# One PSUM bank moved from the row maxima (three to two) to the spare banks of all other stages (two to three)

## The chip, the cores and the metric

The kernel runs on the 8 cores of one Trainium2 chip. Each core has TensorE (PE, with PEld for its weight loads), VectorE (DVE), ScalarE (ACT), GpSimd (POOL) and SyncE (SP, which issues the DMAs here). The metric is the device time of the slowest core, in microseconds (us). A core has 8 PSUM banks of 128 x 512 float32, and this kernel uses all of them, before and after.

## The reference

The input x is (2, 512, 128), with a condition vector per batch and three positions per token. Four conditioned blocks follow each other. In each, the condition gives shift, scale and gate vectors (`c @ ada + b`). With `H = 16` heads of 8:

```python
# layer 0: rmsnorm, q/k normed and rotated, full attention, SwiGLU of width 341
attn = softmax(einsum('bnhd,bmhd->bhnm', q, k) * scale);  x = x + g_msa * (o @ proj_w.T + proj_b)
x = x + g_mlp * ((silu(h2 @ w1.T) * (h2 @ w3.T)) @ w2.T)
# layer 1: layernorm, causal attention, gelu MLP of width 512
# layer 2: layernorm, grouped attention (4 key heads, 16 query heads), gelu MLP of width 512
# layer 3: no attention: x += gate * (gelu(norm @ ssm_w1 + b1) @ ssm_w2 + b2), then a gelu MLP of width 256
```

Each layer ends with `x + gate * MLP(...)`; the result has the shape of x.

## The kernel before, in words

**Work split.** A core has one batch (cores 0 to 3 the first, 4 to 7 the second) and computes layers 0 and 1 for all 512 tokens of it; layers 2 and 3 it computes for its own 128 tokens alone (for layer 2 the keys and values of all tokens). Nothing is exchanged between cores.

**Jobs, ticks and chains.** A job is the attention of 128 query tokens in a layer: jobs 0 to 3 are layer 0, jobs 4 to 7 layer 1 (causal, so 128, 256, 384 and 512 keys), job 8 is layer 2 for the core's own tokens. A job is a row of ticks: a tick is 4 heads against 128 keys: a score product `st` on PE (L1155, L1160), an exponential on ACT (L713, into `probs`), and a value product `pv` on PE (L1180, into `o_acc`). A chain is a group of token tiles that goes through output projection, norms, MLP and the next layer's projections; chains 2 to 7 feed the jobs of layers 1 and 2, chain 8 ends the kernel.

**Row maxima.** Before a job's ticks, each head needs the maximum of its scores over all keys. PE multiplies 128 queries by all keys into a bank `smax` (L1131; causal jobs add a mask product, L1136), and DVE reduces the bank to one column (`nmax`, L928). After eight heads DVE splits the maxima into two bf16 parts (`max_parts`, L940 and L941), PE turns them (`max_rows`, L1143, into a spare bank), ACT copies them (L730), and SP sends them by DMA into spare rows of the query tile `qx`, so that the score product subtracts the maximum by itself. There are 9 x 16 = 144 maxima, numbered in the order of the plan.

**Banks.** There are `MAX_BANKS` banks for the maxima (`smax`), two for the scores (`st`), one for the output (`o_acc`) and `SPARES` spare ones. Maximum number i goes to bank `i % MAX_BANKS`, and PE waits for the reduction number `i - MAX_BANKS` ahead of it. The spare banks serve 14 kinds of stage (`BANKED`: the copies of keys and queries `rep`, `fold`, `max_rows`, norms' transposes `hT`, `oT`, `v`, `split`, `up`, `down` and others); they are numbered in the order of the plan, 135 in all, use n takes bank `n % SPARES`, and PE waits until use `n - SPARES` has been emptied by ACT or DVE (`wait_free`).

**Order.** A plan written by hand and by tables (`START_AT`, `TICK_AT`, `MAX_AT`, `CHAIN_AT`, `REP_AT`) gives each stage a point; `ORDER` sorts the stages by point and, inside a point, by `rank`. Each engine walks `ORDER` from front to back and issues its part of each stage, so an engine whose instruction waits holds everything behind it. Maxima stand in the plan mostly two to a point, one for each half of the heads, with a tick's score products between them and two value products after them. `HEAT` adds PE products whose result nobody reads behind some stages (L1220, into `st`). `rep` (L1300) copies a layer's keys or queries, in three bf16 parts, to the places of each head; ACT (L759, L761) or DVE (L969) empties its bank.

**Start.** Modulation products (`modcol` L1189, `mods` L1198) and the gates' products (`gates` L1208) borrow the maxima's banks before the first maximum; DVE reads them (L872, L952). The first maximum waits for these reads (`gates_ready`, `mod_step`).

Of the kernel before, what the change touches and what calls it, by code (L numbers as in the profile page):

```python
# [23 lines left out]
B, N, D = 2, 512, 128  # L24
# [46 lines left out]
SSM_BIAS = HB0 + 8  # L71
COL_VECS = HB0 + 11

MAX_BANKS = 3
ST_BANKS = 2
SPARES = 2
NMAX_SLOTS = 4
PROB_SLOTS = 4
MAX_HEADS = 8
# [278 lines left out]
def program(nc, t_in, out):  # L358
# [3 lines left out]
    with ctx:  # L362
# [9 lines left out]
        wada = [sb(f"wada{l}", [128, 6, D]) for l in range(LAYERS)]  # L372
# [9 lines left out]
        cond = sb("cond", [128, 1])  # L382
        cond_t = sb("cond_t", [128, 1])
        cond_half = sb("cond_half", [128, 1])
        cond_silu = sb("cond_silu", [128, 1])
        cond_wide = sb("cond_wide", [128, 2, 128])
        mod = sb("mod", [128, LAYERS, 2, 2])
        mod_scale = sb("mod_scale", [128, LAYERS, 2])
        mod_shift = sb("mod_shift", [128, LAYERS, 2])
        gates = sb("gates", [128, LAYERS, 2, D])  # L390
# [53 lines left out]

        smax = [ctx.enter_context(nc.psum_tensor(f"smax{i}", [128, N], f32)) for i in range(MAX_BANKS)]
        st = [ctx.enter_context(nc.psum_tensor(f"st{i}", [128, N], f32)) for i in range(ST_BANKS)]
# [395 lines left out]
        def _(dve):  # L842
# [26 lines left out]
            def modulations(first, end, count):  # L869

                flat = "p l w c -> p (l w c)"
                nc.vector.tensor_tensor(mod[:, :, :, :].rearrange(flat)[:, 2 * first:2 * end], smax[0][:, 2 * first:2 * end],  # L872
                                        col[:, MODB0 + 2 * first:MODB0 + 2 * end], ALU.add).then_inc(mod_step, 1)
                dve.wait_ge(mod_step, count)
                m = mod[:, :, :, :].rearrange("p l w c -> p (l w) c")[:, first:end, :]
                scales, shifts = [a[:, :, :].rearrange("p l w -> p (l w)")[:, first:end] for a in (mod_scale, mod_shift)]
                nc.vector.scalar_tensor_tensor(scales, m[:, :, 1], 1.0, col[:, NW0 + first:NW0 + end], ALU.add, ALU.mult)
                link(nc.vector.scalar_tensor_tensor(shifts, m[:, :, 1], 1.0, col[:, NB0 + first:NB0 + end], ALU.add, ALU.mult))
                nc.vector.tensor_tensor(shifts, shifts, m[:, :, 0], ALU.add).then_inc(mod_ready, 1)
# [41 lines left out]
            def stage(s):  # L921
                if s[0] == "max":
                    j, h = s[1:]
                    i = MAXES[s[1:]]
                    c = R * (h // PLACES) + h % R
# [4 lines left out]
                elif s[0] == "max_parts":  # L930
                    j, k = s[1:]
# [14 lines left out]
                elif s[0] == "evacuate":  # L946

                    dve.wait_ge(ld_row, 16)
                    for i in range(2):
                        dve.wait_ge(gates_full, i + 1)  # L950
                        g0 = (GATE_ROW0 + 4 * i) * D
                        nc.vector.tensor_tensor(gates[:, 2 * i:2 * i + 2, :, :].rearrange("p l w f -> p (l w f)"), smax[1 + i][:, :],  # L952
                                                row[:, g0:g0 + 4 * D], ALU.add).then_inc(gates_ready, 1)
                    dve.wait_ge(mods_full, 2)
                    modulations(1, 2 * LAYERS, 2)
# [17 lines left out]
                elif s[0] == "norm":  # L973
                    m, l, w = s[1:]
                    t0, n = CHAINS[m]
                    i = m % 2
# [5 lines left out]
                    for t in range(n):  # L982
                        if l == 0:
                            last = nc.vector.tensor_scalar(xn[i][:, t, :], x[:, t0 + t, :], rstd[i][:, t:t + 1], None, ALU.mult)
                        else:
                            last = nc.vector.tensor_scalar(xn[i][:, t, :], x[:, t0 + t, :], mv[i][:, t, 0:1], rstd[i][:, t:t + 1],  # L986
                                                           ALU.subtract, ALU.mult)
                        last.then_inc(xn_ready, 1)
                elif s[0] == "hT" and s[2:] == (2, 0):
# [6 lines left out]
                    for t in range(n):  # L996
                        here, pick = hT[m][:, 128 * t:128 * t + 128], sel[:, t0 + t:t0 + t + 1]
                        if t0 + t == 0:
                            last = nc.vector.tensor_scalar(h_own[:, :], here, pick, None, ALU.mult)
                        else:  # L1000
                            last = nc.vector.scalar_tensor_tensor(h_own[:, :], here, pick, h_own[:, :], ALU.mult, ALU.add)
# [4 lines left out]
                elif s[0] == "qk_scale":  # L1006

                    i = s[1]
# [3 lines left out]
                    w = row[:, QKW0 + D * i:QKW0 + D * i + D].rearrange("p (a c) -> p a c", a=1)  # L1012
# [18 lines left out]
                elif s[0] == "qk_unit":  # L1031

                    i = s[1]
# [6 lines left out]
                    for e in range(2):  # L1040
                        last = nc.vector.tensor_tensor(into[:, :, :, e, :], heads[:, :, :, e, :], wide[:, :, :, e, :], ALU.mult)
                    last.then_inc(qk_ready, 1)
                elif s[0] == "split":
                    m, l = s[1:]
# [4 lines left out]
                elif s[0] == "mid":  # L1049
                    m, l = s[1:]  # L1050
# [33 lines left out]
        def _(pe):  # L1084
# [31 lines left out]
            def stage(s):  # L1116
# [67 lines left out]
                elif s[0] == "modcol":  # L1184
# [1 line left out]
                    pe.wait_ge(ld_ada_first, 16)  # L1186
                    pe.wait_ge(ld_cond, 16)
                    for k in range(2):
                        last = mm(smax[0][:, k:k + 1], wada[0][:, k, :], cond[:, :], start=True, stop=True)  # L1189
                    last.then_inc(mods_full, 1)  # L1190
                elif s[0] == "mods":

                    pe.wait_ge(mod_step, 1)
                    for l in range(LAYERS):
                        pe.wait_ge(ld_ada[l], 16)
                        for k, chunk in enumerate((0, 1, 3, 4)):
                            if l or k >= 2:
                                last = mm(smax[0][:, 4 * l + k:4 * l + k + 1], wada[l][:, chunk, :], (cond_silu if l else cond)[:, :],  # L1198
                                          start=True, stop=True)
                    last.then_inc(mods_full, 1)  # L1200
                elif s[0] == "gates":

                    pe.wait_ge(cond_ready, 1)
                    for l in (2 * s[1], 2 * s[1] + 1):
                        pe.wait_ge(ld_ada[l], 16)
                        for w, chunk in enumerate((2, 5)):
                            c = 2 * D * (l % 2) + D * w
                            last = mm(smax[1 + s[1]][:, c:c + D], cond_wide[:, int(l > 0), :], wada[l][:, chunk, :],  # L1208
                                      start=True, stop=True)
                    last.then_inc(gates_full, 1)  # L1210
                elif s[0] == "heat":
# [195 lines left out]
```

## Time and profile before

| | us |
|---|---|
| median of 3 runs (range) | 230.55 (230.48 to 231.09) |
| profiled execution: its time | 230.86 |
| its span, slowest core | 229.1 |
| spans of the eight cores | 226.4 to 229.1 |
| PE busy | 195.4 (85%) |
| DVE busy | 146.7 (64%) |
| ACT busy | 137.0 (60%) |
| maxima reduced by DVE (L928) | 78.0 in 144 instructions |

How to read the profile: times are from the span's start on the slowest core, core 2. Busy time is counted per engine; PE's includes the time that a product takes to run through, so a busy PE is not one at its peak. A bracket in a row of a timeline is the idle time of the engine just before, with what ended it. In a list of waits, "A <- B" is the time that A stood until B was done. Consecutive equal instructions are merged in a timeline row, with their count behind an x.

### The profile page before, as it was taken

What the parts mean: (1) busy time and instruction counts of PE and PEld (TensorE: products, weight loads), DVE (VectorE), ACT (ScalarE), POOL (GpSimd) and SP (SyncE); (2) the same over time, 40 slices, a digit from 0 to 9 for tenths busy, and PEclk for the clock granted to TensorE, in tenths of its full rate; (3) what the DMA queues carried; (4) which work ended last, traced back from release to release, by engine and by line L of the source; (5) the groups of instructions that cost most, each with busy time, mean ns of one, the idle gap of its engine ahead of it and who ended that gap; (6) DMA issues with size and microseconds to landing.
All of it is one profiled execution on the core that took longest, in us unless ns stands there. A gap on an engine that the chain in (4) does not pass through costs nothing.

```text
span 229.1 us, 6123 instructions; the slowest of 8 cores (226.4 to 229.1 us)
## 1 busy us (share of the span) xinstructions
PE 195.4 (85%) x2388; PEld 131.8 (58%) x2388; DVE 146.7 (64%) x394; ACT 137.0 (60%) x286; POOL 47.5 (21%) x97
## 2 busy tenths in 40 slices
PE   0659998899998999898799899998978889887755
PEld 0559743565655665575577666666746664334633
DVE  3888649989988784445769795782535549702220
ACT  5673573887876666754253666679874551486242
POOL 6564000454401012000041030240332100000120
PEclk9995599999999999999589999999999999999997
DMA  4899621000000000000000000000000000000000
GB/s 89 55 378 269 201 74 33 4 5 1 4 3 1 4 6 4 0 3 0 1 4 1 4 4 4 3 4 3 1 3 0 0 3 0 4 2 3 0 1 11
DMA packets 7326, 6.78 MB, mean 30 GB/s; under 512 B 1837, under 2 KB 6274, under 8 KB 7298
## 3 DMA queue, kind: packets, MB, share of 16 engines
q1 hardware_dynamic: 7298, 6.40, 11.2%
q8 instruction: 19, 0.31, 0.6%
q14 instruction: 9, 0.07, 0.1%
HBM read 5.67 MB, written 0.07 MB: 25 GB/s over the span
## 4 chain that ended last, share of the span: by engine, by line
PE 63%; DVE 13%; ACT 8%; DMA 7%; issue 5%; SPq 2%; POOL 1%; DVEq 0%; ACTq 0%
PE o_acc L1180 12%; PE smax L1131 8%; PE st L1160 8%; DVE nmax L928 7%; PE spare L1300 7%; DMA wada<-in_wada 5%; PE spare L1347 4%; PE st L1220 4%; PE spare L1311 3%; PE spare L1113 3%; PE smax L1198 2%; PE spare L1227 2%; ACT probs L713 2%; DMA qx<-max_rows 2%; PE smax L1136 2%
## 5 line engine op out<-in xcount | busy, mean ns | idle before, releaser
L928 DVE TENSOR_REDUCE nmax<-smax 128x1 f32<-128x512 f32 (+3 forms) x144 | 78.0, 595 | 13.1 <-PE smax L1136 7.1
L713 ACT ACTIVATE probs<-st 128x512 f32<-128x512 f32 x120 | 65.0, 593 | 16.4 <-PE st L1160 11.5
L1131 PE MATMUL smax<-kx,qx 64*128 64x512 bf16 (+3 forms) x144 | 39.3, 353 | 4.4 <-DVE nmax L928 3.8
L1180 PE MATMUL o_acc<-probs,vx 128*9 128x128 f32 x960 | 38.1, 274 | 0.4 <-POOL probs L689 0.4
L1160 PE MATMUL st<-qx,kx 64*128 64x128 bf16 x416 | 31.7, 219 | 1.1 <-ACT probs L713 0.7
L660 POOL TENSOR_TENSOR rstd<-ve,minus_half 128x1 f32<-128x1 f32 (+1 forms) x17 | 10.4, 611 | 94.8 <-DVE ve L896 78.3
L1180 PEld LDWEIGHTS o_acc<-probs,vx 128*9 128x9 f32 x960 | 19.6, 89 | 9.7 <-issue 2.4
L1160 PEld LDWEIGHTS st<-qx,kx 64*128 64x128 bf16 x416 | 20.6, 95 | 7.7 <-ACT probs L713 3.9
L1131 PEld LDWEIGHTS smax<-kx,qx 64*128 64x128 bf16 x144 | 11.8, 93 | 21.1 <-DVE nmax L928 10.2
L759 ACT ACTIVATE kx<-spare,edge 128x512 bf16<-128x512 f32 (+1 forms) x19 | 12.6, 664 | 13.3 <-PE spare L1300 12.8
L1220 PE MATMUL st<-lay_k,ident 128*128 128x256 bf16 x126 | 19.5, 276 | 0.5 <-ACT probs L713 0.5
L1300 PE MATMUL spare<-parts,lay_k 128*128 128x128 bf16 (+2 forms) x114 | 16.6, 277 | 2.1 <-ACT parts L804 1.0
L907 DVE TENSOR_TENSOR x<-spare,x 128x128 f32<-128x128 f32 (+1 forms) x16 | 5.2, 323 | 20.0 <-PE spare L1347 14.4
L689 POOL TENSOR_SCALAR_AFFINE_SELECT probs<-probs 128x512 f32<-128x512 f32 x16 | 9.9, 640 | 37.5 <-ACT probs L713 37.5
L780 ACT ACTIVATE hT<-spare,mod_shift,mod_scale 128x128 f32<-128x128 f32 (+1 forms) x17 | 8.4, 495 | 10.3 <-PE spare L1247 10.3
L1136 PE MATMUL smax<-mask_h,ident_h 64*128 64x128 bf16 x128 | 14.4, 226 | 0.0
L1220 PEld LDWEIGHTS st<-lay_k,ident 128*128 128x128 bf16 x126 | 11.9, 100 | 3.4 <-issue 1.4
L1300 PEld LDWEIGHTS spare<-parts,lay_k 128*128 128x128 bf16 x114 | 8.3, 100 | 7.7 <-issue 1.9
L1247 PE MATMUL spare<-ident,xn 128*128 128x128 f32 x23 | 6.5, 328 | 5.9 <-DVE xn L986 4.8
L1347 PE MATMUL spare<-wdown,hidden 128*128 128x128 f32 (+1 forms) x68 | 10.2, 294 | 1.1 <-ACT hidden L829 0.8
L1136 PEld LDWEIGHTS smax<-mask_h,ident_h 64*128 64x128 bf16 x128 | 9.8, 98 | 1.9
L1062 DVE RECIPROCAL rden<-spare 128x16 f32<-128x16 f32 x9 | 2.3, 251 | 13.0 <-PE spare L1227 13.0
(139 smaller groups left out, 285.8 us busy)
## 6 DMA issues: line engine op xcount, KB each, us to landing
wada<-in_wada SPq DMA_DIRECT2D x3, 384.0 KB, 11.6
row<-in_row_vecs SPq DMA_DIRECT2D x1, 896.0 KB, 10.5
wqkv<-in_wqkv SPq DMA_DIRECT2D x3, 192.0 KB, 8.8
qx<-parts SPq DMA_DIRECT2D x12, 48.0 KB
wup<-in_wup SPq DMA_DIRECT2D x2, 256.0 KB, 7.1
wdown<-in_wdown SPq DMA_DIRECT2D x2, 256.0 KB, 8.3
wup<-in_wup SPq DMA_DIRECT2D x1, 341.0 KB
qx<-max_rows SPq DMA_DIRECT2D x18, 4.0 KB
```

The costliest lines, as they stand in the source:

```text
L660: pool.tensor_tensor(rstd[m % 2][:, 0:n], ve[m % 2][:, 0:n], minus_half[:, 0:n], ALU.pow).then_inc(rstd_ready, 1)
L689: pool.affine_select(out=here, in_=here, compare_op=ALU.is_ge, fill=0.0, base=0, pattern=[[0, R], [1, 128]], channel_multiplier=-1).then_i ...
L713: nc.scalar.activation(probs[:, v % PROB_SLOTS, :], st[v % ST_BANKS][:, :], ACT.Exp, scale=SCALE).then_inc(exp_done, 1)
L759: last = nc.scalar.activation(into, here, ACT.Identity, bias=edge[:, :])
L928: nc.vector.tensor_reduce(nmax[:, n % NMAX_SLOTS, c:c + 1], smax[i % MAX_BANKS][:, 0:max_keys(j)], AX.X, ALU.max, negate=True).then_inc(sm ...
L1131: last = mm(smax[i % MAX_BANKS][:, 0:n], qx[l % 2][rows_, h % PLACES, q_slice(j)], kx[l % 2][rows_, k_place(l, h), 0:n], start=True, stop= ...
L1136: last = mm(smax[i % MAX_BANKS][:, n - 128:n], ident_h[rows_, plane, :], mask_h[rows_, plane, :], start=False, stop=i2 == 1)
L1160: last = mm(st[v % ST_BANKS][:, 128 * r:128 * r + 128], kx[l % 2][rows_, p, 128 * kt:128 * kt + 128], qx[l % 2][rows_, p, q_slice(j)], sta ...
L1180: last = mm(o_acc[VW * r:VW * r + HD + 1, 128 * g:128 * g + 128], vx[l % 2][:, H * kt + R * g + r, :], probs[:, v % PROB_SLOTS, 128 * r:12 ...
L1220: mm(st[v % ST_BANKS][:, 0:256], ident16[:, :], lay["k"][:, 0, 0:2, :].rearrange("k p m -> k (p m)"), start=True, stop=True)
L1300: last = mm(bank(*s)[:, n * a:n * a + n], lay[side][:, part, p if l < 2 or side == "q" else R * p, :], parts[m % 2][:, part, src:src + n], ...
L1347: last = mm(bank(*s)[:, D * t:D * t + D], hidden[m % 2][0:k, i, 128 * t:128 * t + 128], wdown[l][0:k, i, :], start=i == 0, stop=i == HID_T ...
```

## The change

It sets `MAX_BANKS` to 2 and `SPARES` to 3. As the gates' two banks would otherwise be numbers 1 and 2 of the maxima, the gates go to numbers 0 and 1, and the modulation products to the first score bank, `st[0]`. No instruction is added or removed, and the plan stays as it was.

```diff
-MAX_BANKS = 3
+MAX_BANKS = 2
 ST_BANKS = 2
-SPARES = 2
+SPARES = 3
...
-                nc.vector.tensor_tensor(mod[:, :, :, :].rearrange(flat)[:, 2 * first:2 * end], smax[0][:, 2 * first:2 * end],
+                nc.vector.tensor_tensor(mod[:, :, :, :].rearrange(flat)[:, 2 * first:2 * end], st[0][:, 2 * first:2 * end],
...
-                        nc.vector.tensor_tensor(gates[:, 2 * i:2 * i + 2, :, :].rearrange("p l w f -> p (l w f)"), smax[1 + i][:, :],
+                        nc.vector.tensor_tensor(gates[:, 2 * i:2 * i + 2, :, :].rearrange("p l w f -> p (l w f)"), smax[i][:, :],
...
-                        last = mm(smax[0][:, k:k + 1], wada[0][:, k, :], cond[:, :], start=True, stop=True)
+                        last = mm(st[0][:, k:k + 1], wada[0][:, k, :], cond[:, :], start=True, stop=True)
...
-                                last = mm(smax[0][:, 4 * l + k:4 * l + k + 1], wada[l][:, chunk, :], (cond_silu if l else cond)[:, :],
+                                last = mm(st[0][:, 4 * l + k:4 * l + k + 1], wada[l][:, chunk, :], (cond_silu if l else cond)[:, :],
...
-                            last = mm(smax[1 + s[1]][:, c:c + D], cond_wide[:, int(l > 0), :], wada[l][:, chunk, :],
+                            last = mm(smax[s[1]][:, c:c + D], cond_wide[:, int(l > 0), :], wada[l][:, chunk, :],
```

## Rows read from the trace of the kernel before

**Rows 1.** Stages: length, busy (count) of PE, PEld, DVE, ACT, POOL, clock, DMA

```profile
40.00:64.00 24.00, 23.20 (x431) 14.46 (x430) 22.57 (x45) 19.23 (x38) 11.11 (x25) 1.00 0.01 3
112.00:126.00 14.00, 13.53 (x163) 10.05 (x162) 10.60 (x35) 6.40 (x17) 3.45 (x6) 0.83 0.01 2
187.60:199.40 11.80, 10.83 (x88) 5.48 (x86) 10.41 (x20) 3.18 (x8) 0.00 (x0) 1.00 0.00 0
```

**Rows 2.** Waits, whole span: us in total, times, longest us

```profile
PEld smax L1131 <- DVE nmax L928: 10.2, 28, 1.4
```

**Rows 3.** Timeline of DVE, 56 to 61: start, us, what, count

```profile
56.03 3.67 DVE L928 TENSOR_REDUCE nmax<-smax 128x1 f32<-128x512 f32 x6
```

**Rows 4.** Timeline: last read of the modulations, first scores

```profile
28.60 0.16 DVE L872 TENSOR_TENSOR mod<-smax,col 128x14 f32<-128x14 f32 x1
...
41.14 0.36 PE L1160 MATMUL st<-qx,kx 64*128 64x128 bf16 x5 [0.27 <-DMA qx<-max_rows]
```

**Rows 5.** Timeline of PE's weight loads and DVE, 71 to 74

```profile
71.45 0.09 PEld L1131 LDWEIGHTS smax<-kx,qx 64*128 64x128 bf16 x1 [0.22 <-issue]
...
72.09 1.28 DVE L928 TENSOR_REDUCE nmax<-smax 128x1 f32<-128x512 f32 x2
...
72.83 0.09 PEld L1131 LDWEIGHTS smax<-kx,qx 64*128 64x128 bf16 x1 [1.29 <-DVE nmax L928]
```

**Rows 6.** Timeline of PE's weight loads and DVE, 189 to 192

```profile
189.34 0.22 PEld L1131 LDWEIGHTS smax<-kx,qx 64*128 64x128 bf16 x3 [0.16 <-issue]
189.77 3.68 DVE L928 TENSOR_REDUCE nmax<-smax 128x1 f32<-128x512 f32 x6 [0.35 <-PE smax L1131]
...
190.51 0.09 PEld L1131 LDWEIGHTS smax<-kx,qx 64*128 64x128 bf16 x1 [0.30 <-DVE nmax L928]
...
191.38 0.09 PEld L1131 LDWEIGHTS smax<-kx,qx 64*128 64x128 bf16 x1 [0.21 <-issue]
```

**Rows 7.** Timeline of PE's weight loads, 58 to 61

```profile
59.70 0.09 PEld L1131 LDWEIGHTS smax<-kx,qx 64*128 64x128 bf16 x1
...
60.65 0.09 PEld L1131 LDWEIGHTS smax<-kx,qx 64*128 64x128 bf16 x1 [0.17 <-issue]
```

**Rows 8.** 96.4 to 138.5: waits; then L928: length, DVE busy (count), clock, DMA

```profile
PEld smax L1131 <- DVE nmax L928: 3.8, 9, 1.4
...
96.40:138.50 42.10, 17.90 (x48) 0.92 0.01 2
```

**Rows 9.** Timeline of PE's weight loads and DVE, 98 to 101

```profile
99.09 0.09 PEld L1131 LDWEIGHTS smax<-kx,qx 64*128 64x128 bf16 x1
...
99.95 0.68 DVE L928 TENSOR_REDUCE nmax<-smax 128x1 f32<-128x128 f32 x3
```

**Rows 10.** Timeline of PE's weight loads and DVE, 150 to 154

```profile
151.54 0.09 PEld L1131 LDWEIGHTS smax<-kx,qx 64*128 64x128 bf16 x1 [0.22 <-DVE nmax L928]
...
152.38 1.88 DVE L928 TENSOR_REDUCE nmax<-smax 128x1 f32<-128x512 f32 x3
```

**Rows 11.** Timeline of ACT and PE's weight loads, 27 to 32

```profile
27.76 2.29 ACT L759 ACTIVATE kx<-spare,edge 128x512 bf16<-128x512 f32 x3 [1.00 <-PE spare L1300]
...
29.34 0.67 PEld L1300 LDWEIGHTS spare<-parts,lay_q 128*128 128x128 bf16 x12 [0.50 <-ACT kx L759]
...
30.87 0.67 PEld L1300 LDWEIGHTS spare<-parts,lay_q 128*128 128x128 bf16 x12 [0.44 <-ACT qx L761]
31.65 0.10 PEld L1131 LDWEIGHTS smax<-kx,qx 64*128 64x128 bf16 x2
```

**Rows 12.** Timeline of PE at the first and the last of six waits

```profile
82.06 0.68 PE L1347 MATMUL spare<-wdown,hidden 128*128 128x128 f32 x4 [0.24 <-issue]
...
127.40 0.52 PE L1227 MATMUL spare<-ident,o_sb 128*128 128x128 f32 x3 [0.52 <-DVE rest L1047]
```

**Rows 13.** Cores: span, mean granted TensorE clock

```profile
core 0: 229.1 us, clock 0.978
...
core 7: 226.4 us, clock 0.992
```

## The prediction

> **What bounds the kernel now.** I read the busy time by stage first, then the list of who waited for whom, then the timelines of the places where the maxima stand. Busy time by stage [rows 1]: in the attention of layer 0 (40 to 64 us) VectorE (DVE) is busy 22.57 of 24.00 us and TensorE (PE) 23.20, and in the last job's maxima (187.6 to 199.4 us) DVE is busy 10.41 of 11.80. There the row-maximum reductions set the pace, with little slack on either side. In layer 1 (112 to 126 us) DVE is busy 10.60 of 14.00 and PE 13.53, at a mean clock of 0.83. The list of waits [rows 2] says that PE's weight loads for the maxima already wait 10.2 us for the reductions, 28 times, with three banks. The code says why: PE's queue is in order, and the load of maximum number i waits until reduction i-3 is done. With two banks it waits for reduction i-2, one reduction later. A reduction of 512 columns takes 0.68 us alone, and in a row one ends every 0.60 us (3.67 us for six) [rows 3].
>
> **The edits that cost nothing.** The modulation products move from a bank of the maxima to `st[0]`, the gates to `smax[0]` and `smax[1]`. The count and shape of instructions stay. The last read of the modulation bank is the 0.16 us sum at 28.60 us, and the first scores are written to `st[0]` at 41.14 us [rows 4]: 12.4 us of cover. Without it 0.16 us would stand ahead of the first scores. The first maximum waited for the gates' and the modulations' reads before and still does. No DMA is moved in SP's queue, and POOL has no new wait. Cost 0.
>
> **Two banks in a steady run of pairs.** Maxima come in pairs A, B with scores and value products behind them. A load starts 0.06 us after the reduction that it waits for (the first of two reductions from 72.09 us ends at 72.77, the load is at 72.83) [rows 5]; from the load to its own reduction are 0.43 us (189.34 to 189.77) [rows 6]. With two banks the next B loads once this B is reduced: A's load + 0.43 + 0.68 + 0.60 + 0.06 = 1.77 us. From B's load to the next pair's A, PE needs 0.95 us for one score set, two value products and what stands there (59.70 to 60.65) [rows 7]. One B to A and one A to B are two pairs: (1.77 + 0.95) / 2 = 1.36 us a pair, where DVE alone needs 1.20. So DVE starves for 0.16 us a pair, and whatever PE has queued behind the waiting load (that tick's scores, then the value products) is late with it. From 41 to 77 us there are 23 pairs. In nine of them DVE has something else to do behind the pair (six splits of maxima, two folds, one update of x), which covers the hole. 14 x 0.16 = 2.2; I take **+2.0**, as DVE is not busy to the last tenth. Ends: 0, if PE's own waits for ScalarE (ACT) take it up, and 23 x 0.16 = 3.7.
>
> Here the Trainium skill ("Perfetto Trace Analysis", section "Optimizing Tensor Performance", Matmuls) says that independent groups should rotate through different PSUM banks, so that emptying one bank overlaps the next group's matmuls. Two banks rotate too, and by that alone this term and the next ones would be 0; it is the first rival below.
>
> **Two banks where DVE makes a detour.** At 71.45 us PE loads a maximum of job 3 without a wait while DVE updates x; the next load stands until 72.83 us, for the first of the two reductions from 72.09 [rows 5]. With two banks the first one stands until 72.83 and the second until 72.09 + 1.28 + 0.06 = 73.43 us. Behind it are the scores of two ticks. PE idles there anyway, so only one reduction step is new: **+0.6** (ends 0 and 1.4, the whole wait).
>
> **Layer 1, jobs 4 to 6 (96 to 138 us).** Nine loads wait there today, and 48 reductions take 17.90 us, 0.37 us each [rows 8]; each of the nine would wait for one reduction more: 3.4 us. A new wait comes on top: the load at 99.09 us would stand until the first of the three reductions from 99.95 us is done, near 100.3 us, which is 1.2 us, with the down product of chain 3 and the next key copies queued behind it [rows 9]. Together at most 4.6. Since PE is not full in this stage [rows 1] and DVE has time left, less than half stays: **+2.0**, ends 0.8 and 4.6.
>
> **Job 7.** The load at 151.54 us would wait for the first of three reductions from 152.38 us: to 153.12 us, 1.6 us later [rows 10]. Behind it stand two score sets, the fold of job 6 and the transposes of chain 5. DVE reduces until 154.26 us anyway and can't take the fold earlier: **+0.8**, ends 0 and 1.6.
>
> **Job 8.** Three loads go together at 189.34 us. The third would wait until the first of the six reductions from 189.77 is done, to 190.51 us, where today the fourth waits for it [rows 6]. With a heating block between, PE takes 0.87 us (190.51 to 191.38) from one B to the next load. By the same loop (1.77 + 0.87) / 2 = 1.32, 0.12 more than DVE's 1.20, in 8 pairs: **+0.9**, ends 0.4 and 1.5 (the third load's 1.0 whole, and 0.5 behind it). This stage's reductions release the last job's scores, so it counts fully.
>
> **The third spare bank.** At 29.34 and 30.87 us PE's loads of key and query copies wait 0.50 and 0.44 us for the copy two before [rows 11]. ACT empties them almost without a pause (three in 2.29 us), so most of that is ACT's time. With a third bank PE runs one copy ahead and the first maximum, at 31.65, can start up to 0.75 us earlier; the pairs that follow have key copies between them and lose some 0.45 of it with two maxima banks (three pairs at the 0.16 above). Net **-0.3**, ends -0.75 and +0.4. Later PE stands for a spare bank six times until 128 us: the first is the down product at 82.06 us with 0.24 us, the last the fold at 127.40 us with 0.52 us [rows 12], the other four 0.1 to 0.2 us each. That is some 1.4 us, and I take **-1.2** of it as real, since what PE does sooner partly waits for ACT then. Ends 0 and -1.6. After the last job each stage needs the one before, and no spare bank is waited for: 0.
>
> **The sum.** +2.0 + 0.6 + 2.0 + 0.8 + 0.9 - 0.3 - 1.2 = +4.8 us. The profiled execution took 230.86 us (span 229.1 and 1.76 around it), so 235.7 there; the median of the runs is 0.31 below the profiled one, so **235.4 us**. All ends low: -1.15; all high: +13.1.
>
> **Rivals.**
> - *DVE never starves, and the spare bank wins.* A two-bank loop without PE work between loads holds DVE: 0.06 + 0.43 is less than 0.60. Then only PE's waits grow, and only the last two terms count: 230.55 - 1.5 = 229.0 us, faster. It decides where PE gets from B to the next A in under 0.63 us (twice 1.20, less the 1.77 above). For it: where nothing but maxima stands in the queue, loads follow each other faster than that. Against it: 0.87 in job 8 [rows 6] and 0.95 in layer 0 [rows 7]. 0.10.
> - *Half and half.* PE's own waits take up the stalls, and the spares pay the rest: 230.6 us. Against it: PE busy 23.20 of 24 us [rows 1]. 0.10.
> - *Nothing is taken up.* Every stall passes down PE's queue at nearly its full size, and no spare gain shows: 230.55 + 10.5 = 241 us. For it: in-order queue, full stages. Against it: reductions that come late because DVE was busy don't stop DVE. 0.12.
> - *TensorE's clock.* It was granted 0.83 of full speed in the mean between 112 and 126 us [rows 1], so at the lower level (1.2 GHz) for a third of it, behind a stage in which a load stood up to 1.4 us for a reduction [rows 8]. The core with mean clock 0.992 ended 2.7 us before one with 0.978 [rows 13]. More standing could bring another such stretch: 235.4 + 2.7 = 238.1 us. 0.14. The Trainium skill ("TensorE: Matmul & The Clock Gate", section "A second HAM failure mode: psum-queue depth-cycling") tells of a kernel that idled briefly between groups as it cycled through PSUM banks and swung between the two levels. By that rule this rival is the likelier; the trace shows one such stretch here, with three banks.
>
> **How the numbers follow.** Forecast 235.4 us, 0.54, with 233.0 to 237.5 as its own range. The range leaves out the first rival and most of the third: 230.4 to 240.8 us. A measurement of this kernel tells about 0.3% (0.7 us) from no change. Faster 0.10 (the first rival), within it 0.08 (most of the second), slower 0.82.
>
> **What would show it.** Right: PE's waits for reductions clearly above 28 and 10.2 us; pairs of about 1.36 us in layer 0 with DVE idle before reductions; the load of job 3 standing twice; the fold of layer 1 without its 0.52 us. Wrong: DVE's stage times of [rows 1] unchanged, so that the reductions stay back to back (first rival), or a later first scores set than 41.14 us, which would turn the -0.3 round; or the loss lying in a stage with a lower clock than now and the same waits.

## The result, and the profile after

The changed kernel takes 239.04 us (median of 4 runs, 238.67 to 239.71) against 230.55 (230.48 to 231.09): a ratio of 1.036, with a 95% interval of 1.0338 to 1.0382. That is 8.5 us slower. The forecast was 235.4, with 233.0 to 237.5 as its own range and 230.4 to 240.8 as the wide one: the sign and the cause hold, the size was too small by 3.6 us. Times are medians over all executions; the ratios and their intervals leave out those in which the cores of one die ran slower than the others.

The profiled execution's slowest core is core 5, with a span of 237.2 us. Its list of the waits of PE's weight loads (what waited, for whom: us in total, times, longest us) begins:

```profile
PEld smax L1131 <- DVE nmax L928: 20.6, 44, 1.6
```

This answers [rows 2]: 10.2 us in 28 waits became 20.6 us in 44. Each of the 144 loads now needs the reduction two before it instead of three before it. Below this is called the earlier wait, as PE comes to each reduction one load earlier.

Busy time by stage on the same core, in the columns of [rows 1]: layer 0, and the last job, which begins 5.4 us later by the clock of this trace.

```profile
40.00:64.00 24.00, 21.58 (x409) 13.37 (x403) 21.36 (x42) 18.66 (x38) 11.10 (x25) 1.00 0.01 3
...
193.00:205.00 12.00, 10.61 (x66) 4.89 (x63) 9.17 (x17) 1.63 (x5) 0.00 (x0) 0.92 0.00 0
```

In layer 0, at the full clock before and after, DVE fell from 22.57 to 21.36 us of 24 and PE from 23.20 to 21.58; both got less done in the same time (45 to 42 DVE instructions, 431 to 409 products). In the last job DVE fell from 10.41 of 11.80 to 9.17 of 12.00, here at a mean clock of 0.92, as this core was at the lower level of 1.2 GHz from 203 us on. Neither engine took over as the bound. They wait for each other.

The timeline of PE's weight loads and of DVE shows how, at the place of job 3 that [rows 5] show of before:

```profile
70.37 1.29 DVE L928 TENSOR_REDUCE nmax<-smax 128x1 f32<-128x512 f32 x2 [1.43 <-PE smax L1131]
...
73.43 1.28 DVE L928 TENSOR_REDUCE nmax<-smax 128x1 f32<-128x512 f32 x2
...
74.17 0.09 PEld L1131 LDWEIGHTS smax<-kx,qx 64*128 64x128 bf16 x1 [1.60 <-DVE nmax L928]
74.76 0.09 PEld L1131 LDWEIGHTS smax<-kx,qx 64*128 64x128 bf16 x1 [0.50 <-DVE nmax L928]
```

DVE updates x between 71.89 and 73.43 us. Two banks are full then, and the next load stands 1.60 us, the one behind it 0.50 us more. Before, the first of the two went through and only the second stood, 1.29 us. The row at 70.37 shows the other half: DVE itself had been idle for 1.43 us for a product of PE. Before, it was idle for 0.83 us there:

```profile
69.04 1.29 DVE L928 TENSOR_REDUCE nmax<-smax 128x1 f32<-128x512 f32 x2 [0.83 <-PE smax L1131]
```

The fold of layer 1, which stood 0.52 us for a spare bank [rows 12], now comes with no wait in front of it:

```profile
130.31 0.66 PE L1227 MATMUL spare<-ident,o_sb 128*128 128x128 f32 x4
```

The next table puts the traces side by side. A stage runs from the first weight load of one step to the first weight load of another on PE; the number is the shortest length among the eight cores, so that a stretch at the half clock (1.2 GHz) on some of them drops out. In jobs 4 to 6 all eight cores have one, and it stays in the number: 3.4 us of it in the shortest of before and of runs 1, 2 and 4, but 6.8 us in that of the changed kernel. Most stages agree to 0.02 us between cores and between kernels that don't differ there. "Two and two" and "wait alone" are runs 1 and 2 below, the last three columns runs 3 to 5 (only what differs from before by over 0.05 us is printed there).

| stage | before | changed | two and two | wait alone | 0–63 | 64–111 | 112–143 |
|---|---|---|---|---|---|---|---|
| first maximum to first scores | 9.28 | 10.11 | 10.11 | 10.11 | 10.11 | | |
| to the 41st score set (20 pairs) | 29.22 | 31.88 | 31.93 | 31.93 | 31.93 | | |
| to the swiglu of chain 2 (job 3's detour) | 6.61 | 7.21 | 7.21 | 7.21 | 7.21 | | |
| to the first maximum of job 4 | 19.51 | 18.44 | 19.51 | 19.50 | | | |
| jobs 4 to 6, to the copies ahead of job 7 | 39.24 | 42.21 | 42.66 | 42.71 | | 42.65 | |
| to maximum (7, 13) | 13.56 | 13.55 | 13.56 | 13.55 | | | |
| job 7, to the transposes of chain 6 | 5.56 | 7.13 | 7.14 | 7.14 | | | 7.14 |
| to the first maximum of job 8 | 31.93 | 31.59 | 31.93 | 31.93 | | | |
| job 8, to score set 112 | 14.37 | 15.75 | 15.75 | 15.76 | | | 15.74 |
| to the end | 26.45 | 26.48 | 26.46 | 26.46 | | | |
| sum | 195.72 | 204.35 | 206.25 | 206.31 | 199.87 | 199.15 | 198.72 |

From before to changed: +0.83, +2.66, +0.60, -1.07, +2.97, +1.57, -0.34, +1.38 and nothing elsewhere, together +8.6. The part ahead of the first maximum is shorter by 0.6 (30.11 to 29.54 on the quickest cores; single cores scatter by over 1 us there). That makes 8.0 of the 8.5 us measured. Some 1 us of the +2.97 is the clock's, by an estimate: cores of before with 3.4, 6.8 and 10.2 us at 1.2 GHz take 39.2 to 39.3, 40.1 to 40.4 and 41.2 us for jobs 4 to 6.

### The profile page after: what moved, and what is told of

It is laid out like the page before. It is cut to its first block, busy times and chain, and to the rows that moved or that the text cites. A ratio compares the mean times of both kernels' runs of the same rounds, so it can differ in the third digit from the quotient of the medians.

```text
span 237.2 us, 6123 instructions; the slowest of 8 cores (235.3 to 237.2 us)
## 1 busy us (share of the span) xinstructions
PE 197.0 (83%) x2388; PEld 132.0 (56%) x2388; DVE 147.8 (62%) x394; ACT 137.3 (58%) x286; POOL 47.2 (20%) x97
## 4 chain that ended last, share of the span: by engine, by line
PE 57%; DVE 22%; ACT 8%; issue 6%; DMA 2%; POOL 2%; SPq 1%; DVEq 0%; ACTq 0%
DVE nmax L928 12%; PE o_acc L1180 9%; PE smax L1131 9%; PE spare L1300 7%; PE st L1160 5%; PE st L1220 5%; PE spare L1347 3%; PE spare L1311 3%; ACT probs L713 3%; PE spare L1113 2%; PE spare L1262 2%; PE spare L1227 2%; PE spare L1247 2%; PE smax L1136 2%; DMA wada<-in_wada 1%
## 5 line engine op out<-in xcount | busy, mean ns | idle before, releaser
L928 DVE TENSOR_REDUCE nmax<-smax 128x1 f32<-128x512 f32 (+3 forms) x144 | 79.3, 594 | 19.2 <-PE smax L1131 10.0
L1131 PE MATMUL smax<-kx,qx 64*128 64x512 bf16 (+3 forms) x144 | 44.0, 360 | 13.2 <-DVE nmax L928 11.9
L1160 PE MATMUL st<-qx,kx 64*128 64x128 bf16 x416 | 32.2, 222 | 0.8 <-ACT probs L713 0.3
L1131 PEld LDWEIGHTS smax<-kx,qx 64*128 64x128 bf16 x144 | 12.4, 94 | 34.7 <-DVE nmax L928 20.6
L1180 PEld LDWEIGHTS o_acc<-probs,vx 128*9 128x9 f32 x960 | 20.1, 90 | 9.5 <-issue 2.8
L1160 PEld LDWEIGHTS st<-qx,kx 64*128 64x128 bf16 x416 | 20.6, 95 | 5.6 <-ACT probs L713 2.7
L1220 PE MATMUL st<-lay_k,ident 128*128 128x256 bf16 x126 | 20.4, 286 | 0.7 <-ACT probs L713 0.7
L689 POOL TENSOR_SCALAR_AFFINE_SELECT probs<-probs 128x512 f32<-128x512 f32 x16 | 9.8, 634 | 41.6 <-ACT probs L713 41.6
L1300 PE MATMUL spare<-parts,lay_k 128*128 128x128 bf16 (+2 forms) x114 | 15.5, 268 | 2.3 <-ACT parts L804 1.7
L1136 PE MATMUL smax<-mask_h,ident_h 64*128 64x128 bf16 x128 | 15.1, 225 | 0.0
L1136 PEld LDWEIGHTS smax<-mask_h,ident_h 64*128 64x128 bf16 x128 | 10.2, 98 | 2.0
L1347 PE MATMUL spare<-wdown,hidden 128*128 128x128 f32 (+1 forms) x68 | 10.2, 296 | 0.8 <-ACT hidden L829 0.8
```

Of the source, the lines that this page charges most:

```text
L928: nc.vector.tensor_reduce(nmax[:, n % NMAX_SLOTS, c:c + 1], smax[i % MAX_BANKS][:, 0:max_keys(j)], AX.X, ALU.max, negate=True).then_inc(sm ...
L1131: last = mm(smax[i % MAX_BANKS][:, 0:n], qx[l % 2][rows_, h % PLACES, q_slice(j)], kx[l % 2][rows_, k_place(l, h), 0:n], start=True, stop= ...
L1136: last = mm(smax[i % MAX_BANKS][:, n - 128:n], ident_h[rows_, plane, :], mask_h[rows_, plane, :], start=False, stop=i2 == 1)
L1160: last = mm(st[v % ST_BANKS][:, 128 * r:128 * r + 128], kx[l % 2][rows_, p, 128 * kt:128 * kt + 128], qx[l % 2][rows_, p, q_slice(j)], sta ...
L1180: last = mm(o_acc[VW * r:VW * r + HD + 1, 128 * g:128 * g + 128], vx[l % 2][:, H * kt + R * g + r, :], probs[:, v % PROB_SLOTS, 128 * r:12 ...
L1220: mm(st[v % ST_BANKS][:, 0:256], ident16[:, :], lay["k"][:, 0, 0:2, :].rearrange("k p m -> k (p m)"), start=True, stop=True)
```

## The experiments

The theory: the loss is the earlier wait of the maxima's loads, less what the third spare bank gives back. The rivals: the banks themselves count; the loss is the clock's; the sizes of the prediction hold and something else is missing. Where none of these is at stake, the text of the expectation names its own.

**1. Two banks for the maxima, two spares (the given-away bank unused).** Against the changed kernel:

```diff
-SPARES = 3
+SPARES = 2
```

> The changed kernel with two spare banks instead of three, and two banks for the maxima as in it: the bank that the change gave away is not used at all. Wait theory: the whole loss is the maxima's load waiting for the reduction two before instead of three before, and the third spare bank gives part of it back. By the stages of the two traces on core 4 (up to the first fold 0.6, pairs of layer 0 2.7, detour of job 3 0.6, layer 1 to its sixth job 4.1, job 7 2.4, job 8 1.55) the loss is 12.0 us before what the spare bank gives back, some 2.7, so this run is at 239.0 + 2.7 = 241.7 us, between 240.5 and 243. Rival, spare bank worthless: 239.0, within 0.5 us. Rival, the third spare bank does harm by bringing ScalarE's work earlier onto its other users: below 238.

Measured: 243.8 us (ratio to before 1.0558, 1.0527 to 1.059). That is above the expected range: the bank given away is worth 4.8 us to the spare side (4.6 by the ratios), not 2.7. Stage by stage it is 0.6 ahead of the first maximum, 0.05, 1.07, 0.45 and 0.34, or 2.5 us. In jobs 4 to 6 the shortest lengths hide a part of it, as they hold unequal stretches at the half clock: with 6.8 us of it cores take 43.71 and 43.79 us here and 42.21 to 42.31 in the changed kernel, with 10.2 us 44.29 to 44.77 and 43.28. So at equal clock it is 1.0 to 1.6 us there instead of 0.45, and 3.1 to 3.7 in all. The rest is not in the stage lengths; the slowest core of this run has half-clock stretches at 77, 115 to 125 and 163 us.

**2. The kernel before, with the earlier wait alone.**

```diff
-                    if i >= MAX_BANKS:
-                        pe.wait_ge(smax_free, i - MAX_BANKS + 1)
+                    lag = 2 if True else MAX_BANKS
+                    if i >= lag:
+                        pe.wait_ge(smax_free, i - lag + 1)
```

> The kernel before, three banks for the maxima and two spare, but the load of maximum i waits for the reduction of maximum i-2 instead of i-3, for all 144. No bank is moved and no bank's name changes. Wait theory: this wait is all that the change does to the maxima, so the time equals that of the run with two and two banks, near 241.7 us (240.5 to 243), and above the changed kernel. Rival, the banks themselves count (what is written beside what is read, or the modulations read from another bank): 231 to 235, well below the run with two and two. Rival, the sizes of the prediction (2.6 for layer 0, 2.0, 0.8 and 0.9): 236.9.

Measured: 243.86 us (1.0554, 1.0523 to 1.0585), the time of run 1, though three banks still rotate and the modulations and gates lie where they lay. The first waits in the two lists, run 1 and then this run (its line numbers are one higher):

```profile
PEld smax L1131 <- DVE nmax L928: 20.1, 42, 1.6
```

```profile
PEld smax L1132 <- DVE nmax L928: 20.1, 42, 1.6
```

The stage lengths agree within 0.05 us in every stage. So the wait is the whole of what the change takes from the maxima, and which bank is written or read beside it costs nothing here. The banks theory falls, and so do the prediction's sizes (236.9). The theory held in the equality, and missed its own number by 2 us: 10.6 us of the 12.75 lie in the stages, the rest is looked for in runs 3 and 6.

**3 to 5. The earlier wait for a part of the maxima.** Run 3 replaces `True` above by `i < 64` (layer 0), run 4 by `64 <= i < 112` (jobs 4 to 6), run 5 by `i >= 112` (jobs 7 and 8).

> The kernel before with the earlier wait for the maxima 0 to 63 alone (layer 0). Wait theory: +0.6 to the first fold, +2.7 in the pairs, +0.6 at job 3 = 230.6 + 3.9 = 234.5 us, between 233.6 and 235.4. Rival, the prediction's sizes (2.0 and 0.6): 233.2. Rival, later stages swallow what layer 0 loses (loads and other engines are waited for later in any case): below 232. Rival, the clock: the loss is mostly in the longer stretches at the low clock level after 110 us, so that waits in layer 0 alone leave 231 to 232.

> The kernel before with the earlier wait for the maxima 64 to 111 alone (jobs 4 to 6 of layer 1). Wait theory: +4.1 us, 234.7, between 233.5 and 235.5. Rival, the prediction's size (2.0): 232.6. Rival, the clock: if the low-clock stretch near 112 us grows with it to 6.8 us on the last core, the gain of PE's busy time in that stretch shows it, and the end moves by more on cores where it grows than on those where it had its length before.

> The kernel before with the earlier wait for the maxima 112 to 143 alone (jobs 7 and 8). Wait theory, by the stages of the run with two and two banks: +1.46 +0.11 in job 7, +0.84 +0.50 +0.05 in job 8, +2.96 together, the other stages as before to 0.05 us: 231.0 + 3.0 = 234.0 us, between 233.2 and 235. Rival, the prediction's sizes (0.8 and 0.9): 232.7. Rival, the clock: a new low-clock stretch in job 7 or 8 on the slowest core brings it to 235 to 236.

Measured: 237.83 us (1.0272, 1.022 to 1.0324), 234.87 (1.0183, 1.0145 to 1.022) and 234.64 (1.0172, 1.015 to 1.0194). In the table each part costs in its own stages what it costs in the whole, and nothing comes back later (the sums of the shortest lengths): +4.15, +3.43 and +3.00, which is 10.58 against 10.59 for all at once. Run 4 took 3.8 us, run 5 3.6, near those sums. Run 3 took 6.7 us, above its range, where its stages explain 4.15. Its cores ended between 230.8 and 235.8 us, and the windows tell two of them apart (columns as in [rows 1]; the eighth is the granted clock, 0.50 being the 1.2 GHz level). Core 3, which ended at 230.8:

```profile
38.00:42.00 4.00, 2.73 (x23) 1.68 (x21) 3.33 (x7) 1.74 (x5) 0.00 (x0) 1.00 0.01 3
42.00:46.00 4.00, 3.62 (x75) 2.46 (x79) 3.76 (x8) 3.50 (x7) 2.83 (x6) 1.00 0.02 5
```

Core 5, which ended at 235.6:

```profile
38.00:42.00 4.00, 3.52 (x18) 2.52 (x19) 2.23 (x4) 0.60 (x2) 0.00 (x0) 0.57 0.01 3
42.00:46.00 4.00, 3.56 (x44) 2.28 (x40) 3.13 (x7) 2.90 (x7) 2.08 (x5) 0.50 0.00 0
```

The second core ran at half the clock and got 44 products done where the first did 75. Four of the eight cores were at 1.2 GHz for 3.4 to 10.2 us somewhere from 38 to 49 us, in the kernel before none. The time of a run is that of its slowest core, so it nearly always holds the longest such stretch.

**6. Run 3, and TensorE's idle time between the first maxima filled.** Nine products that nobody reads:

```diff
+HEAT.update({("max", 0, 11): 1, ("max", 0, 3): 2, ("max", 0, 12): 1, ("max_rows", 0, 0): 3, ("max", 0, 14): 1, ("max", 0, 6): 1})
```

> The kernel with the earlier wait for the maxima 0 to 63 alone (237.8 us), and in addition nine products of TensorE that nobody reads, put where the wait leaves TensorE idle between the maxima of job 0 (34 to 41 us). By the stages the wait alone costs 4.15 us on a stretch at the full clock, so 231.1 + 4.15 = 235.3; the 2.6 us above that are put down to the half clock, which five of eight cores showed between 38 and 49 us or between 77 and 83 us. Clock theory: the half-clock stretch from 38 us goes or grows rare, the time is 235.6, between 234.8 and 236.5, and the stages from 41 us on cost what they did at full clock. Rival, the half clock comes whatever TensorE does in 34 to 41 us: 237.8 within 0.6 and the stretches stay. Rival, the added products delay the maxima: the stage from the first maximum to the first row maxima is longer than 7.43 us.

Measured: 235.51 us (1.0209, 1.0186 to 1.0231), 2.3 us less than run 3 with the same waits. The same two windows of its slowest core:

```profile
38.00:42.00 4.00, 3.37 (x28) 2.00 (x26) 3.28 (x7) 1.69 (x5) 0.00 (x0) 1.00 0.01 3
42.00:46.00 4.00, 3.54 (x73) 2.38 (x77) 3.76 (x8) 3.51 (x8) 2.80 (x6) 1.00 0.02 5
```

The stretch from 38 us is gone on all eight cores; one near 77 us, on three cores in run 3, is on four here. The stages kept their lengths (7.43 us from the first maximum to the first row maxima, as in run 3). So the idle time that the wait opens brings the half clock there, and that is a second, smaller price of the wait. The Trainium skill ("TensorE: Matmul & The Clock Gate", section "A second HAM failure mode: psum-queue depth-cycling") describes this swinging between the two levels in another kernel, caused by short idle between groups; runs 3 and 6 agree with it.

**7. Sixteen such products in job 4 of the kernel before,** in its idle places between 98 and 110 us:

```diff
+HEAT.update({("rep", 2, 1, "q", 1): 2, ("rep", 2, 1, "k", 3): 2, ("max", 4, 12): 2, ("max_rows", 4, 0): 4, ("max", 4, 15): 6})
```

> The kernel before, with sixteen products of TensorE that nobody reads put into its idle places in job 4 (98 to 110 us: 0.40, 0.41, 0.39, 0.61 and 1.35 us idle). On its cores the half-clock stretch that begins at 107 to 112 us is 3.4 to 10.4 us long, and the two cores with the shortest end at 226.4 and 226.6, those with the longest at 228.2 to 229.1. Clock theory: idle time of TensorE brings the half clock, so the stretch goes or is short on all cores, 231.0 - 2.0 = 229.0 us, between 227.5 and 230.3. Rival, it comes whatever stands there: 231.0 within 0.4. Rival, the products delay job 4: above 231.4, and the stages of job 4 longer at the full clock.

Measured: 229.06 us (0.9888, 0.9846 to 0.993): faster than before. The half-clock stretch near 110 us, which every core of before had, is on none of the eight. First core 0 of before, then the slowest core of this run:

```profile
108.00:112.00 4.00, 3.13 (x21) 2.11 (x22) 2.50 (x12) 0.50 (x2) 0.55 (x1) 0.50 0.00 1
112.00:116.00 4.00, 4.00 (x29) 3.00 (x28) 2.12 (x6) 1.31 (x5) 0.00 (x0) 0.50 0.00 1
```

```profile
108.00:112.00 4.00, 3.58 (x33) 2.42 (x31) 2.59 (x13) 0.81 (x3) 0.55 (x1) 1.00 0.00 1
112.00:116.00 4.00, 3.78 (x44) 2.95 (x44) 3.34 (x13) 2.43 (x7) 0.21 (x1) 1.00 0.03 5
```

Jobs 4 to 6 take 37.93 to 37.95 us on all cores, against 39.24 to 41.21. On six of the eight cores another half-clock stretch stands near the end instead, from 222 to 224 us, and the last stage takes 27.0 to 27.2 us there against 26.45. So the 0.83 mean clock in [rows 1] was a cost of the kernel before, on every core, and the column "before" of the table holds 1.3 us of it even on its best core.

**8. Both sets of products in the changed kernel.**

> The changed kernel with the unread products of both earlier runs, nine between the maxima of job 0 and sixteen in job 4. If the loss of the change is the wait itself and only its size at the end is coloured by the clock, the changed kernel keeps its distance of 7.7 us (the sum over stages at their undisturbed lengths) to the kernel before with the sixteen products, 229.1: 236.8 us, between 235.8 and 238.0, and the half-clock stretch at 112 us is gone, those at 77 us and after 150 us may stay. Rival, the loss is the clock's, which the waits brought on: within 3 us of 229.1, below 232. Rival, the products get in the way of the longer waits: 239 or more.

Measured: 242.59 us (1.0495, 1.0458 to 1.0532), 3.5 us more than the changed kernel (3.1 by the ratios). The forecast of 236.8 failed. The time is the one that the last rival named, products that get in the way, but its mechanism is the smaller part. In the changed kernel TensorE idles at other places. Before, maximum (4, 7) stood 1.35 us for its load, and six products went in front of it for nothing. With two banks the load ahead of it, of (4, 15), stands in its place, and the six stood in the way of (4, 7): from the load of (4, 15) to that of (4, 7) it is 0.20 us in the changed kernel and 1.03 here at the full clock, 0.8 us more. The clock went both ways and weighs more. On four cores no half clock is left at 112 us; they take 41.6 us for jobs 4 to 6 (42.2 at best in the changed kernel) and ended at 235.1 to 235.8. The other four had it at 76 us, and again for some 10 us from 113 us on; they take 45.4 to 45.5 us for these jobs and ended at 239.8 to 240.9. Two cores of this run show the two kinds, first core 0 (235.6 us), then core 3 (240.8):

```profile
76.00:80.00 4.00, 4.00 (x73) 2.77 (x74) 3.67 (x8) 3.67 (x8) 0.00 (x0) 1.00 0.00 1
114.00:118.00 4.00, 3.64 (x34) 2.55 (x34) 2.29 (x9) 1.15 (x4) 0.00 (x0) 1.00 0.02 5
```

```profile
76.00:80.00 4.00, 4.00 (x59) 2.60 (x54) 2.65 (x6) 2.76 (x6) 0.00 (x0) 0.61 0.00 1
114.00:118.00 4.00, 3.38 (x17) 2.24 (x17) 1.82 (x9) 0.00 (x0) 0.55 (x1) 0.55 0.00 0
```

The run doesn't bear out the rival that it was meant for either (the loss as the clock's alone: below 232): even its cores without the half clock at 76 and 113 us end at least 7.8 us after every core of run 7 (235.1 to 235.8, against 224.9 to 227.3).

**9. The third maxima bank lent as a spare while no maximum is computed.** The kernel before, with its three banks and its waits; from maximum 63 to 64 and from 127 to 128 the spare uses rotate over three banks, the third one being `smax[2]`. Two waits are added: the first lent use waits for the last reduction of that bank, the next maximum in it for the last lent use's emptying.

```diff
+            banks = SPARES + 1 if maxima in pause else SPARES
+            b = turn % banks
...
+            if use in LENT_AFTER:
+                pe.wait_ge(smax_free, LENT_AFTER[use])
...
+                    if i in LENT_BEFORE:
+                        pe.wait_ge(spare_free[SPARES], LENT_BEFORE[i])
```

> The kernel before, three banks for the maxima and two spare, but the third maxima bank serves as a third spare bank in the two pauses in which no maximum is computed (after maximum 63, about 80 to 98 us, and after maximum 127, about 160 to 195 us): 14 of the 135 spare uses go there. Wait theory, by the stages of the traces (changed kernel against the one with two and two): swiglu of chain 2 to the first maximum of job 4 -1.07, row maxima of chain 7 -0.92, next norm product +0.87, to the third layer's products -0.53, to the first maximum of job 8 +0.29: 1.4 us less than before, 231.0 - 1.4 = 229.6 us, between 228.9 and 230.6. Rival, in these pauses other engines take everything back: 231.0. Rival, the later start of the low-clock stretch or the two added waits cost more than that: above 231.3.

Measured: 230.86 us (0.9997, 0.9969 to 1.0026): no change. The second pause gave what was expected (-0.92, +0.87, -0.53, +0.33 and -0.04 in its stages), the first one lost 0.44 instead of gaining 1.07. The timeline of its slowest core there:

```profile
81.45 1.28 DVE L960 TENSOR_REDUCE nmax<-smax 128x1 f32<-128x512 f32 x2
...
82.24 0.42 PEld L1261 LDWEIGHTS smax<-ident,o_sb 128*128 128x128 f32 x4 [1.73 <-issue]
```

The fold of job 2 got the lent bank and stood 1.73 us. The profile names only "issue" (no releaser that it shows) as what ended it, but the first of the two reductions from 81.45 us, that of maximum 62, is over some 0.1 us before the load: 81.45 + 0.68 [rows 3] = 82.13.

**10. The same, lent from the next row maxima on.**

```diff
+            if s == ("max_rows", 3, 1):
+                settled = True
+            banks = SPARES + 1 if maxima == 128 or maxima == 64 and settled else SPARES
```

> The kernel before with the third maxima bank lent as a spare in the same two pauses, but in the first pause from the second row maxima of chain 3 on, and not for fold 2, whose load waited 1.73 us there for the reduction of maximum 62 instead of 0.21. Wait theory: the late reduction was what took the first pause's gain, so that pause now gives up to 1.1 us (the products of the second layer and the swiglu of chain 3 stood 0.48, 0.46 and 0.15 us for a bank) and the second one 0.3: 231.0 - 1.0 = 230.0 us, between 229.3 and 230.8. Rival, other engines give it back: 231.0 within 0.3.

Measured: 230.45 us (0.9955, 0.993 to 0.9981). The first pause is now 18.91 us against 19.51. The second one is 31.87 against 31.93 and gave almost nothing: the row maxima come 0.92 us earlier, and by the next norm product 0.87 of it is gone again. That ScalarE, which works between the two, takes it back is argued, not shown.

**11. Run 10 with the sixteen products of run 7.**

> The bank lent later and the sixteen products together. If both theories hold, the sum of the two: 231.0 - 1.0 - 2.0 = 228.0 us, between 226.5 and 229.8; if the half clock does not depend on them, 230.0; if neither gives anything, 231.0.

Measured: 228.2 us (0.9866, 0.9829 to 0.9902), the lowest median here, 0.86 us under run 7. The times of the two overlap (227.6 to 229.2 and 227.8 to 229.7), but the first pause is 18.91 us on all eight cores here and 19.51 or 19.52 there. Three banks stay with the maxima when there are maxima, and the spare side gets a third one when there are none.

**12. The other direction: four banks for the maxima, one spare.**

> The other direction: four banks for the maxima, one spare. What the spare uses would wait for, taken from the trace of before by the time between the freeing of one use's bank and the load of the next: 77 of the 134 loads stand before the use ahead of them is freed, by 59.8 us together; what the maxima wait for there is 34 waits of 8.4 us on core 4. Bank theory: the spare side decides, 231 + 30 to 60 us less at most 8 us, forecast 265 us, between 250 and 285. Rival, the maxima's bank is worth as much as in the other direction (10.7 us) and the spare uses hide: below 235.

Measured: 304.92 us (1.3135, 1.3073 to 1.3198), far above the range. The sum of 59.8 us took each late load by itself; that each one also moves all that comes behind it in PE's queue is a likely reason, but no run tests it. The clock is a part as well: the cores of this trace have means of 0.83 to 0.88, those of before 0.96 to 0.99. In the list of its waits a load for a spare bank has the largest sum of PE's, and DVE and ACT wait for what PE writes there:

```profile
DVE x L907 <- PE spare L1347: 28.8, 8, 7.6
ACT kx L759 <- PE spare L1300: 27.3, 17, 4.2
...
PEld spare L1300 <- ACT kx L759: 14.7, 13, 1.7
```

From one spare to two is worth over 70 us (the fourth maxima bank counted in), from two to three 4.8 us.

## Why the prediction was wrong in size

The mechanism is shown: run 2 does nothing but the earlier wait and has the time of run 1. The size is the sum of its terms, and these were mis-sized, with what the stages measured:

- **The steady pairs of layer 0:** +2.0 forecast, +2.7 measured (20 of the 23 pairs). The failed step is that in nine of them DVE's other work "covers the hole". In the mean a pair takes 29.22 / 20 = 1.46 us before and 31.93 / 20 = 1.60 with the wait, 0.14 more, close to the 0.16 that the loop gave. Pair by pair it is not so, and the agreement is in part luck: between two cores at the full clock (core 4 of before, core 6 of run 2; from score set to score set) eight of the twenty pairs are longer by 0.21 to 0.46 us, 2.7 us together, and the other twelve by nothing in their sum. The pairs right behind four of the five splits of maxima are among the eight (0.21 to 0.44 us): DVE's other work goes with the hole rather than covering it. Nor was the pace 1.20 before: it went from 1.1 to 2.2 us.
- **The detour of job 3:** +0.6 forecast, +0.6 measured, and the two standing loads are there (1.60 and 0.50 us).
- **Jobs 4 to 6:** +2.0 forecast, +3.4 measured. "Less than half stays" failed: at the same 3.4 us of half clock before and in run 2, three quarters of the 4.6 stayed. One of the loads named stands as forecast, the one that stood at 99.09 us without a wait [rows 9]:

```profile
102.24 0.09 PEld L1131 LDWEIGHTS smax<-kx,qx 64*128 64x128 bf16 x1 [1.16 <-DVE nmax L928]
```

- **Job 7:** +0.8 forecast with 1.6 as its end, +1.57 measured. "DVE reduces until 154.26 us anyway and can't take the fold earlier" failed: two loads stand, not one, and what PE has behind them is late by all of it.

```profile
155.85 0.09 PEld L1131 LDWEIGHTS smax<-kx,qx 64*128 64x128 bf16 x1 [0.60 <-DVE nmax L928]
157.50 0.09 PEld L1131 LDWEIGHTS smax<-kx,qx 64*128 64x128 bf16 x1 [0.88 <-DVE nmax L928]
```

- **Job 8:** +0.9 forecast, +1.38 measured, near the upper end. The third load's wait stands whole (0.96 us at 196.13, answering 190.51 in [rows 6]), and the pairs behind it add the rest.

```profile
196.13 0.09 PEld L1131 LDWEIGHTS smax<-kx,qx 64*128 64x128 bf16 x1 [0.96 <-DVE nmax L928]
```

- **The first maxima:** net -0.3 forecast. The gain of the spare bank ahead of the first maximum is there, some 0.6 us, but the maxima behind it cost 0.83 us instead of 0.45: the net is +0.2. The prediction named a later first scores set than 41.14 us as what would show this wrong. That test was a poor one. By it the step looks right (39.77 us on core 5), but core 5 reached its first maximum at 29.66 us and core 2 of before at 31.65, and by the stage, 9.28 to 10.11, the step failed.

```profile
39.77 0.44 PE L1160 MATMUL st<-qx,kx 64*128 64x128 bf16 x5
```

- **The later spare waits:** -1.2 forecast, -1.86 measured by the shortest lengths (1.07, 0.45 and 0.34), -2.4 to -3.0 at equal clock in jobs 4 to 6 (run 1). They were more than the six waits on the list; that an earlier product also lets others start sooner is the likely reason.
- **The edits at nothing** (modulations and gates in other banks) cost nothing: run 2 leaves them out and has the stage lengths of run 1.

With the wait the terms summed to 0.45 + 2.0 + 0.6 + 2.0 + 0.8 + 0.9 = 6.75 us and measured 10.6; with the spare bank, 1.95 and 2.5 (3.1 to 3.7 at equal clock). Both sides were sized too small, so part of the error of the waits cancelled in the total. (The high ends add up to 13.2 us, not 13.1.) Each of the discounts ("covers the hole", "less than half stays") came out too large: on a path where PE and DVE release each other in turn, a wait of PE is soon a wait of DVE.

Of the rivals, "DVE never starves" and "half and half" are out by run 2. "Nothing is taken up" had the size of the waits (10.5, whose working it doesn't show, against 10.6) and was wrong only in leaving out the spare's gain. The clock was a part and not the cause: it brought 2 to 2.6 us to runs 1 to 3, and in the changed kernel, beyond what before had of it, the estimated 1 us of jobs 4 to 6 and at most the 0.4 of 8.5 us that lie outside the stage lengths. The clock rival's 238.1 us lay nearest to the result, yet 7.0 us are lost in stages at the full clock (+0.83, +2.66, +0.60, +1.57 and +1.38). That rival counted one half-clock stretch in the trace of before, whose core 2 has three (from 17.7, 109.9 and 225.9 us). By the Trainium skill's rule that groups should rotate through banks ("Perfetto Trace Analysis", section "Optimizing Tensor Performance", Matmuls) these terms would be 0: two banks rotate as well as three, and the traces show 10.6 us between them.

What stays open is the rest of the third spare bank's worth, 4.8 us by the runs and 3.1 to 3.7 by the stages at equal clock. The other half-clock stretches of run 1 fit, but no run took them away there. Nor does any run show why the added products of run 8 left the half clock at 76 us on four cores and not on the others.

## What to carry to other kernels

A buffer is worth what its users wait for in their busiest stage: take away a bank and price every load by the reduction that it would then wait for, and strike a wait from the sum only where the row shows idle time of both engines behind it. Lend a buffer in the pauses of its first user instead of giving it away, and look at what the first borrower has to wait for. Filler products on TensorE belong where this very kernel idles; after an edit that moves the waits they can stand in the way (0.8 us in run 8).

## What the runs showed that was not expected

- Stages repeat to 0.02 us between cores and kernels where neither the code nor the clock differs, so the shortest length of a stage among the cores tells a cost of 0.1 us that the whole time (some 0.5 us between runs) can't.
- Nine unread products between 34 and 41 us took the half clock away from 38 us on all cores, and sixteen between 98 and 110 us took it away near 110 us, where every core had 3.4 to 10.2 us of it in the kernel before (six cores had another near the end instead); that was worth 2.3 us in run 6 and, by the ratio, 1.1% in run 7.
- In run 8 the same four cores had the half clock at 76 us and again for about 10 us from 113 us on, and the other four neither.
